# A Mamba and mixture-of-experts layer: router weight as a 129th column, accumulating gather, first normalisation on ScalarE, input products interleaved with scans

**Profiler page.** One profiled execution on the slowest core, in us unless ns is written; L12 is line 12 of the kernel. 1 busy time (PEld: TensorE's weight loads), 2 busy tenths in 40 slices (PEclk: granted clock), 3 DMA queues, 4 the chain that ended last, 5 costly groups with the idle time before them and its releaser, 6 DMA issues.

```text
span 860.2 us, 14320 instructions
## 1 busy us (share of the span) xinstructions
PE 659.4 (77%) x4322; PEld 526.4 (61%) x4322; DVE 708.4 (82%) x1458; ACT 516.6 (60%) x970; POOL 558.6 (65%) x452
## 2 busy tenths in 40 slices
PE   3356576876889869895899778995999567889686
PEld 1134455764678547783688457973788446778555
DVE  3699999889988899799999999789999999324452
ACT  5273084667577947676677846785678413665534
POOL 1357458658865887668874886488866885525442
PEclk8596598997699959997799859995899859899979
DMA  4343446874467646674578537665567455375410
GB/s 109 122 144 105 138 146 196 256 250 154 137 222 219 178 162 202 201 243 157 169 216 249 189 119 232 201 194 195 172 222 232 139 196 171 119 221 175 131 37 26
DMA packets 82089, 149.32 MB, mean 174 GB/s; under 512 B 9405, under 2 KB 51145, under 8 KB 81993
## 3 DMA queue, kind: packets, MB, share of 16 engines
q1 hardware_dynamic: 69192, 135.13, 49.3%
q0 software_dynamic: 4096, 8.40, 2.9%
q10 hardware_dynamic: 8704, 4.72, 1.9%
HBM read 132.80 MB, written 15.40 MB: 172 GB/s over the span
## 4 chain that ended last, share of the span: by engine, by line
PE 32%; DVE 31%; issue 14%; ACT 8%; POOL 7%; DMA 6%; DVEq 1%; SPq 1%; ACTq 0%; POOLq 0%
DVE state L1304 9%; DVE state L1318 6%; PE psU L767 5%; PE psT L781 5%; PE psY L637 5%; DVE psB L1299 4%; DMA weights<-in_w_pack 3%; PE psD L661 3%; PE psB L631 2%; DMA xT_sb<-in_xT 2%; POOL prod L1350 2%; PE psU L695 2%; PE psU L808 2%; PE psU L810 2%; DVE bst L1241 2%
## 5 line engine op out<-in xcount | busy, mean ns | idle before, releaser
L1350 POOL TENSOR_TENSOR prod<-state,c_wide 128x1024 f32<-128x1024 f32 x128 | 301.6, 2364 | 133.6 <-DVE state L1318 111.9
L631 PE MATMUL psB<-parts,sel 128*128 128x512 bf16 x256 | 114.5, 455 | 118.7 <-DVE state L1318 68.8
L1299 DVE TENSOR_TENSOR psB<-dx,psB 128x512 f32<-128x512 f32 x256 | 166.8, 684 | 22.0 <-PE psB L631 16.2
L893 ACT ACTIVATE decay<-delta,a_sb 128x1024 f32<-128x1024 f32 x128 | 141.4, 1140 | 50.5 <-DVE state L1318 49.1
L1318 DVE TENSOR_TENSOR_SCAN state<-decay,state,psB 128x512 f32<-128x512 f32 x128 | 163.3, 1276 | 8.7
L637 PE MATMUL psY<-ident,prod 128*128 128x128 f32 x1024 | 165.3, 318 | 0.6 <-POOL prod L1350 0.5
L637 PEld LDWEIGHTS psY<-ident,prod 128*128 128x128 f32 x1024 | 149.2, 168 | 12.0 <-issue 7.5
L1304 DVE TENSOR_TENSOR_SCAN state<-decay,psB 128x512 f32<-128x512 f32 x128 | 155.3, 1213 | 0.1
L934 ACT ACTIVATE hid<-psU,weights 128x128 f32<-128x128 f32 x352 | 100.0, 368 | 52.1 <-PE psU L767 49.6
L631 PEld LDWEIGHTS psB<-parts,sel 128*128 128x128 bf16 x256 | 26.2, 103 | 167.9 <-DVE state L1318 95.0
L767 PE MATMUL psU<-yT_sorted,weights 128*128 128x128 f32 x704 | 95.9, 280 | 9.5 <-DMA weights<-in_w_pack 5.1
(11 more groups left out here) (163 smaller groups left out, 1034.8 us busy)
## 6 DMA issues: line engine op xcount, KB each, us to landing
c_wide<-c_rows SPq DMA_DIRECT2D x128, 512.0 KB, 5.1
weights<-in_w_pack SPq DMA_DIRECT2D x88, 514.0 KB, 4.0
xT_sb<-in_xT SPq DMA_DIRECT2D x8, 512.0 KB, 4.8
y_sorted<-rows_in SPq DMA_DIRECT2D x16, 256.0 KB, 3.3
xt<-in_x SPq DMA_DIRECT2D x8, 512.0 KB, 5.0
rows_out<-result SPq DMA_DIRECT2D x16, 256.0 KB, 5.5
out<-x ACTq DMA_DIRECT2D x16, 256.0 KB, 2.8
y_sorted<-rows_in SPq DMA_DIRECT2D x8, 192.0 KB, 4.8
```

The lines of the kernel that those rows point to most:

```text
L631: pe.matmul(tokens(psB, c, h), sel[:, s, :], parts[:, c.n % 2, h * HALF:h * HALF + c.hw], start=True, stop=True).then_inc(b_ready, 1)
L893: nc.scalar.activation(decay[:, g % NDECAY, w], delta[:, n % 2, w], ACT.Exp, scale=a_sb[:, s:s + 1]).then_inc(decay_ready, 1)
L1299: v.tensor_tensor(tokens(psB, c, h), dx[:, n % 2, h * HALF:h * HALF + c.hw], tokens(psB, c, h), ALU.mult).then_inc(inp_ready, 1)
L1350: g_.tensor_tensor(prod[:, g % NPROD, w], state[:, g % NSTATE, w], c_wide[:, g % NC, w], ALU.mult).then_inc(prod_ready, 1)
```

**Old kernel.**

| what | before |
|---|---|
| median of 3 runs | 867.79 us |
| profiled execution, its own time | 861.96 us |
| its span in the profile | 860.2 us |
| busy: VectorE / TensorE / GpSimd / ScalarE | 708.4 / 659.4 / 558.6 / 516.6 us |
| mean granted TensorE clock | 0.857 of full speed |
| HBM traffic | 172 GB/s over the span |

**Task.**

```python
def step(h, inps):
    x_t, d_t, B_t, C_t = inps
    bar_A = jnp.exp(jnp.minimum(d_t[:, :, None] * A, 2.0))
    bar_B = jnp.clip(d_t[:, :, None] * B_t[:, None, :], -2.0, 2.0)
    h = jnp.clip(bar_A * h + bar_B * x_t[:, :, None], -100.0, 100.0)
    y = jnp.sum(h * C_t[:, None, :], axis=-1) + x_t * D_param
    return (h, y)
...
routing = jax.nn.softmax(flat @ Wr + br, axis=1)
top1_w = jnp.max(routing, axis=1)
top1_i = jnp.argmax(routing, axis=1)
hid = jax.nn.silu(jnp.einsum('nd,edf->enf', flat, up_w) + up_b[:, None, :])
all_out = jnp.einsum('enf,efd->end', hid, down_w) + down_b[:, None, :]
sel = jnp.take_along_axis(jnp.swapaxes(all_out, 0, 1), top1_i[:, None, None], axis=1)[:, 0, :]
out = ssm_out + (sel * top1_w[:, None]).reshape(Bb, Ll, d)
mu = jnp.mean(out, axis=-1, keepdims=True)
var = jnp.mean((out - mu) ** 2, axis=-1, keepdims=True)
attn = (out - mu) * jax.lax.rsqrt(var + EPS) * ln_w + ln_b
...
x = _layernorm(x + attn, axis=-1)
x = _layernorm(x + _L0_ffn_ref(x, w_gate, w_up, w_down), axis=-1)
```

**Patch.**

1. The routing weight of a token becomes column 129 of its row of y (`ytok`, `rows_in` and `y_sorted` are 129 wide). It travels with the scatter; ScalarE copies it out of the sorted rows and applies it as the scale of the copy that drains an expert's output.
2. The gather adds the expert rows straight into `ytok` (an accumulating DMA). "combine" and the buffer `chosen_out` go; `ytok` has three buffers where it had two.
3. The first normalisation is an activation on ScalarE ("norm" with k = 0), followed on VectorE by one multiplication by ln_w and one addition of x over 512 columns ("weigh", "affine"), where there were four and four over 128 columns.
4. For all states but the first two of a chunk, the product for a half ("enter") is a task apart: the first half's may be placed ahead of the second scan of the state before, and the second half's comes after the first half's scan.
5. All order lists are new (only the start of one is shown).

```diff
+JOINT = 2
...
 DVE_ORDER = [
-    (-4, "stats", 0, 0), (-2, "scan_rest", 4), (-4, "aggr", 0, 0), (-2, "scan", 5), (-4, "centre", 0),
...
+    (-4, "slots"), (-3, "scan", 3), (-5, "stats", 0, 0), (-3, "scan_rest", 3), (-3, "enter", 4), (-5, "aggr", 0, 0),
+    (-3, "scan", 4), (-3, "enter", 5), (-3, "scan_rest", 4), (-3, "scan", 5), (-5, "weigh", 0), (-5, "affine", 0),
+    (-5, "stats", 0, 1), (-3, "enter", 6), (-3, "scan_rest", 5), (-5, "aggr", 0, 1), (-3, "scan", 6),
+    (-3, "enter", 7), (-3, "scan_rest", 6), (-3, "scan", 7), (-3, "scan_rest", 7), (-5, "stats", 1, 0), (-2, "delta"),
...
+    if name == "enter":
+        return task[1] >= JOINT
...
-        ytok = sb("ytok", [128, 2, 2 * NJ, D])
+        ytok = sb("ytok", [128, 3, 2 * NJ, D + 1])
...
-        rows_in = nc.dram_tensor("rows_in", (MAX_BLOCKS * ROWS, D), F32, kind="Internal").ap()
+        rows_in = nc.dram_tensor("rows_in", (MAX_BLOCKS * ROWS, D + 1), F32, kind="Internal").ap()
...
+                    nc.scalar.activation(w_sorted[:, n % 2, k0:k1], y_sorted[:, k0:k1, D], ACT.Copy).then_inc(weights_copied, 1)
+                    act.wait_ge(weights_copied, c.groups0 + g + 1)
...
-                    nc.scalar.activation(result[:, k, :], bank[d][:, 0:D], ACT.Copy).then_inc(drained[d], 1)
+                    nc.scalar.activation(result[:, k, :], bank[d][:, 0:D], ACT.Identity, scale=w_sorted[:, n % 2, k:k + 1]
+                                         ).then_inc(drained[d], 1)
...
+                    if k == 0:
+                        wait(act, affined[h], c.with_half[h])
...
                         jj = h * NJ + j
-                        src = (moe[:, jj, :], attn[:, jj, :], bank[d][:, j * 128:(j + 1) * 128])[k]
+                        src = (ytok[:, n % 3, jj, 0:D], attn[:, jj, :], bank[d][:, j * 128:(j + 1) * 128])[k]
                         dst = (moe, attn, x2)[k][:, jj, :]
                         ins = nc.scalar.activation(dst, src, ACT.Identity, bias=shift[:, h, j:j + 1],
...
-                    v.reciprocal(top_w[:, n % 2, j], rsmall[:, 2, j]).then_inc(router_steps, 1)
+                    v.reciprocal(ytok[:, n % 3, j, D], rsmall[:, 2, j]).then_inc(router_steps, 1)
...
-                if name == "combine":
-                    (h,) = args
-                    dve.wait_ge(gathered[h], 16 * NJ * (c.with_half[h] + 1))
-                    dve.wait_ge(router_steps, 7 * (n + 1))
-                    wait(dve, affined[h], c.with_half[h])
-                    for j in range(c.hj):
-                        jj = h * NJ + j
-                        ins = v.scalar_tensor_tensor(out=moe[:, jj, :], in0=chosen_out[:, jj, :],
-                                                     scalar=top_w[:, n % 2, jj:jj + 1], in1=ytok[:, n % 2, jj, :],
-                                                     op0=ALU.mult, op1=ALU.add)
-                    ins.then_inc(mixed[h], 1)
                 if name == "stats":
                     h, k = args
                     d = ff_bank(c, h)
                     turn = c.with_half[h]
                     if k == 0:
-                        dve.wait_ge(mixed[h], turn + 1)
+                        dve.wait_ge(gathered[h], 16 * NJ * (turn + 1))
                     elif k == 1:
...
-                if name == "centre":
+                if name == "weigh":
                     (h,) = args
-                    turn = c.with_half[h]
+                    jj = slice(h * NJ, h * NJ + c.hj)
                     if n == 0 and h == 0:
                         dve.wait_ge(consts_in, 16 * LATE)
-                    dve.wait_ge(stats_steps[h], 3 * turn + 1)
-                    for j in range(c.hj):
-                        jj = h * NJ + j
-                        ins = v.scalar_tensor_tensor(out=moe[:, jj, :], in0=moe[:, jj, :], scalar=mv[:, h, j, 0:1],
-                                                     in1=lnw_sb[:, :], op0=ALU.subtract, op1=ALU.mult)
-                    ins.then_inc(centred[h], 1)
+                    dve.wait_ge(normed[h], 3 * c.with_half[h] + 1)
+                    lw = lnw_sb[:, :].rearrange("p (o d) -> p o d", o=1).to_broadcast([128, c.hj, D])
+                    v.tensor_tensor(moe[:, jj, :], moe[:, jj, :], lw, ALU.mult).then_inc(weighed[h], 1)
                 if name == "affine":
                     (h,) = args
                     turn = c.with_half[h]
-                    dve.wait_ge(centred[h], turn + 1)
-                    dve.wait_ge(rstd_ready[h], 3 * turn + 1)
+                    jj = slice(h * NJ, h * NJ + c.hj)
+                    dve.wait_ge(weighed[h], turn + 1)
                     dve.wait_ge(shifted[h], turn + 1)
                     before = [p for p in CHUNKS[:n] if p.halves > h]
                     if before:
                         dve.wait_ge(filled["D"], fills("D", before[-1], ("ff_down", h)))
-                    for j in range(c.hj):
-                        jj = h * NJ + j
-                        ins = v.scalar_tensor_tensor(out=attn[:, jj, :], in0=moe[:, jj, :], scalar=rstd[:, h, j:j + 1],
-                                                     in1=xt[:, jj, :], op0=ALU.mult, op1=ALU.add)
-                    ins.then_inc(affined[h], 1)
+                    v.tensor_tensor(attn[:, jj, :], moe[:, jj, :], xt[:, jj, :], ALU.add).then_inc(affined[h], 1)
...
+                if name == "enter":
+                    (s,) = args
+                    with dve.If(clips[0] > 0):
+                        dve.nop()
+                    with dve.Else():
+                        enter(c, s, 0)
+                    dve.nop()
                 if name == "scan":
                     (s,) = args
                     g = S * n + s
+                    wait(dve, prod_ready, g - NSTATE + 1)
+                    spreads = S * c.halves0 + s * c.halves
                     if s == 0:
                         clips[0] = dve.value_load(clip_flag[0:1, 0:1], min_val=0, max_val=128)
                         dve.wait_ge(dx_ready, n + 1)
...
-                        for h in range(c.halves):
-                            dve.wait_ge(b_ready, spreads + h + 1)
-                            v.tensor_tensor(tokens(psB, c, h), dx[:, n % 2, h * HALF:h * HALF + c.hw], tokens(psB, c, h),
-                                            ALU.mult).then_inc(inp_ready, 1)
+                        if s < JOINT:
+                            for h in range(c.halves):
+                                enter(c, s, h)
                         dve.wait_ge(decay_ready, g + 1)
                         dve.wait_ge(inp_ready, spreads + 1)
                         before = carry[:, s:s + 1] if c.follows else 0.0
                         v.tensor_tensor_scan(state[:, g % NSTATE, 0:c.hw], decay[:, g % NDECAY, 0:c.hw],
                                              tokens(psB, c, 0), before, ALU.mult, ALU.add
                                              ).then_inc(first_scanned if c.halves == 2 else state_ready, 1)
+                        if s >= JOINT and c.halves == 2:
+                            enter(c, s, 1)
                     dve.nop()
...
+            def enter(c, s, h):
+
+                dve.wait_ge(b_ready, S * c.halves0 + s * c.halves + h + 1)
+                v.tensor_tensor(tokens(psB, c, h), dx[:, c.n % 2, h * HALF:h * HALF + c.hw], tokens(psB, c, h), ALU.mult
+                                ).then_inc(inp_ready, 1)
+
...
+                        pool.wait_ge(router_steps, 7 * (n + 1))
                         for m in range(3):
                             wait(pool, sorted_in[m], 16 * c.with_group[m])
                         wait(pool, scattered, 16 * c.tiles0)
                     g_.indirect_dma_start(rows_in, bass.IndirectOffsetOnAxis(slot[:, n % 2, j:j + 1].bitcast(U32), 0),
-                                          ytok[:, n % 2, j, :], None).then_inc(scattered, 16)
+                                          ytok[:, n % 3, j, :], None).then_inc(scattered, 16)
                 if name == "gather":
                     (j,) = args
                     if j == 0:
                         pool.wait_ge(stored, 16 * (c.groups0 + len(c.groups)))
                     if j % NJ == 0:
-                        wait(pool, mixed[j // NJ], c.with_half[j // NJ])
-                    g_.indirect_dma_start(chosen_out[:, j, :], None, rows_out,
-                                          bass.IndirectOffsetOnAxis(slot[:, n % 2, j:j + 1].bitcast(U32), 0)
-                                          ).then_inc(gathered[j // NJ], 16)
+                        pool.wait_ge(y_copied, n + 1)
+                    g_.indirect_dma_start(ytok[:, n % 3, j, 0:D], None, rows_out,
+                                          bass.IndirectOffsetOnAxis(slot[:, n % 2, j:j + 1].bitcast(U32), 0),
+                                          compute_op=ALU.add).then_inc(gathered[j // NJ], 16)
                 if name == "rstd":
                     h, k = args
                     turn = c.with_half[h]
                     hj = slice(0, c.hj)
```

(83 more changed lines are left out.)

233 lines of the change are left out of this document (120 added, 113 removed), and 6 rows, old and new, of the table SP_ORDER.

**After the run.** The kernel now needs 0.97% more time.

The kernel after takes 874.06 us (median of 13 runs, 870.99 to 877.63) against 866.37 us before in the same rounds: 1.0097 of the time before, 95% interval 1.0070 to 1.0124. It is about 1% slower, where 838 us was forecast.

The account below looks back on a forecast made before the run. VectorE was taken to bound the steady part, until TensorE becomes the limit. From 867.8 us, minus 28 (chunks), minus 3 (products ahead of scans), plus 1 (end), came about 838 us, between 820 and 856.

Parts of the forecast that it names:

- VectorE sets the pace of the steady part, GpSimd with 65 busy of 90 us has room: Steady part: VectorE, busy 83 of 90 us, sets the pace, against TensorE 74, GpSimd 65 and ScalarE 64.
- VectorE loses 5.4 us a chunk: VectorE, each chunk: combine, centre and affine leave, 9.0 us; four new 512-column passes at 0.9 us cost 3.6 us.
- The price of the fourteen branches: Each chunk: fourteen more branches at about 0.06 us, priced from idle time ahead of second scans, cost 0.8 us.
- So the chunk gets shorter by nearly as much, 28 us in six: Six chunks whose normalisations run under scans: each gets 4.6 us shorter net, 28 us in all.
- At the end 1 us is lost to the ScalarE step: End, VectorE busy 49 of 126 us: nothing saved, and the new ScalarE step in the chain loses 1 us.
- Products ahead of a scan save 3 us: Products placed ahead of a scan hide part of TensorE's spreads, about 0.5 us a chunk, 3 us in all.
- The rival, late normalisations after a slow accumulating gather: Slow gather and 516-byte rows delay normalisations; VectorE and TensorE wait 8 us more each chunk, about 890 us; slower: chance 0.08.

**Why the prediction was wrong.**

The main cause of the outcome is the accumulating gather, which the forecast priced at nothing: it holds GpSimd 1.57 us an instruction where the plain gather held it 0.98 us, eight times a chunk. With the plain gather put back alone (y then missing from the sum) the changed kernel took 849.9 us, 0.9874 of the kernel before, instead of 1.0097; with the accumulating gather put alone into the kernel before, that one took 1.0319. Without it the change would have been a gain of 1.3%; it costs 2.2%, some 19 us. That is about half of the 36 us between forecast and time: with the plain gather the kernel would still stand at 855 us (0.9874 of 866.4), 17 us above the forecast, because the savings were priced too high.

- *VectorE sets the pace of the steady part, GpSimd with 65 busy of 90 us has room.* This is the step that failed. The 90 us average over two different parts. From the end of a chunk's last scan to the next chunk's scan of state 8 (of 16), GpSimd was busy 35.9 of 42.4 us already before, with 0.3 us between its DMA instructions on top, and ran nearly without a pause beside a VectorE that was nearly full too (40.1 us); the other 52 us were full on VectorE and TensorE. In the first part most of what is added on GpSimd is added to the chunk: the gathers grew by 4.8 us a chunk, the accumulating gather put alone into the kernel before made this part 4.3 us longer (42.9 to 47.2 us, mean of five chunks), and the plain gather took 4.2 us off it in the changed kernel (48.0 to 43.8 us).
- *VectorE loses 5.4 us a chunk.* It lost 36 us in eight chunks, 4.5 each. The new passes cost 0.9 and 0.7 us, no more than forecast, but that the price fitted was luck. It was half of dx's mean of 1.82 us, and this mean mixes two instances of 1.3 and two of 2.3 us that ran beside a GpSimd product; the median of both new passes is 0.69 us. And dx itself took 2.9 instead of 1.8 us in the changed kernel, since its new place puts it beside such a product in every middle chunk. The price of the fourteen branches, 0.8 us a chunk, was not isolated; the idle time ahead of second scans, from which it was read, fell from 4.2 us for 71 of them to 2.3 us for 68.
- *So the chunk gets shorter by nearly as much, 28 us in six.* With the plain gather the middle chunks took 92.1 us against 94.7 us, 2.6 us a chunk where 4.6 was forecast, and all of it in the second part (48.3 against 51.8 us, means of five). The first part did not get shorter (43.8 against 42.9 us): VectorE's saving has no effect where GpSimd is as full. Of the pieces, the normalisation on ScalarE is worth 3.1 us a middle chunk: with it put back on VectorE, the order of the work kept, the kernel got slower, from 1.0097 to 1.0262, and only the second parts grew.
- *At the end 1 us is lost to the ScalarE step.* The end, counted from the seventh chunk's last scan, grew by 5.6 us. With the normalisation back on VectorE it was 4.8 us shorter, with the plain gather 1.8 us. The term was mis-sized: in the end no scans hide the way from VectorE over GpSimd and ScalarE back to VectorE.
- *Products ahead of a scan save 3 us.* Not shown either way as time. VectorE's waits for TensorE's spreads between 150 and 700 us did fall, from 13.7 to 8.0 us. With the products joined again but the new lists kept, the kernel took 1.0647 of before, so the new lists need the split; what the split and lists are worth together against the old ones was not isolated.
- *The rival, late normalisations after a slow accumulating gather.* The direction was right: VectorE waited 19.0 us for the normalised rows in the middle, and 0.3 us with the plain gather. Its size (8 us a chunk) was too large, and its place was not the transfer: from issue to landing the gathers took 3.7 us at the median with and without accumulation. With the plain gather and idle arithmetic on GpSimd behind each, the time rose from 0.9874 to 0.9999. This arithmetic held GpSimd 0.37 us more for each gather where the accumulation holds it 0.60 us more, so 62% of the hold brought back 56% of the cost. GpSimd's occupation accounts for the cost as far as these intervals can tell.

In the Trainium skill, the page "Perfetto Trace Analysis", section "DMA Instruction — SWDGE (GPSIMD)", says that the end which the profiler reports for a DMA issued from GpSimd is the moment its last descriptor is written, not the end of the transfer. The trace agrees: the intervals of 0.98 and 1.57 us are far under the 3.7 us to landing, and they differ where the median landing does not. Read so, a longer interval of such an instruction is time taken from GpSimd's own work.

**What to carry to other kernels.**

Split a steady period at the places where its limit changes before pricing a change; an engine that is 73% busy over the period can be the limit of half of it, and work must not be added there, however much another engine is relieved. An option of a DMA is part of the issuing engine's instruction: read its cost in that engine's rows, before spending it to save arithmetic elsewhere. A wait that shows up new on a fast engine (here VectorE for ScalarE) need not be that step's fault; undo the earliest suspect alone and see whether the wait goes with it.

**What the runs showed of the hardware.**

The accumulating indirect gather of 128 rows of 512 bytes took GpSimd 1.57 us (a mean of 1.64 us, with the same median of 1.56 us, when put into the kernel before) against 0.98 us for the plain one, with the same bytes. From issue to landing both took 3.7 us at the median in the changed kernel, and 3.7 against 3.5 us in the kernel before. The next DMA instruction on GpSimd started 0.30 us behind the end of such an instruction, but 0.15 us behind a small arithmetic one. The queue's packets rose from 4096 to 11264 in every kernel here whose gather accumulates. The 64 gathers are the only difference, so each wrote 112 packets more, (11264 - 4096) / 64. That more packets mean more work to write them is a likely reason, but was only argued.

The product dx (128x1024, both inputs in SBUF) took 1.2 us at its fastest and 2.9 us at the median of the kernel after. The timelines of VectorE and GpSimd there show it beside a product that began 0.5 us earlier:

```profile
543.89 2.95 DVE L1132 TENSOR_TENSOR dx<-delta,xT_sb 128x1024 f32<-128x1024 f32 x1
```

```profile
543.39 2.36 POOL L1359 TENSOR_TENSOR prod<-state,c_wide 128x1024 f32<-128x1024 f32 x1
```

The Trainium skill, page "SBUF — State Buffer", section "Who interferes with whom", states that a VectorE instruction with two SBUF inputs contends with a GpSimd instruction that reads SBUF. These rows agree: dx took 1.7 us more than its fastest while the product ran its usual 2.36 us. In the five of eight chunks in which dx was slow, the two overlap for 1.8 to 1.9 us; in the kernel before, two of the eight dx took 2.3 us, with 1.25 us of overlap. An order list that moves such an instruction beside a GpSimd product changes its price without touching it.
